# POOL's first weight split held until quarter 1 is normalised, quarter 0's low part ahead of quarter 2's statistics, and score tile 3 of head 15 behind the first turn

**Trace summary.** The page is one execution under the profiler, slowest core; times in us unless marked ns, Lnnn a source line. Parts: engine busy times, 40 slices in busy tenths (PEclk is TensorE's granted clock), DMA queues, the critical chain, the costliest instruction groups (busy, mean ns, idle before and its releaser), DMA issues.

```text
span 293.7 us, 5274 instructions; the slowest of 8 cores (289.8 to 293.7 us)
## 1 busy us (share of the span) xinstructions
PE 282.3 (96%) x1776; PEld 255.6 (87%) x1776; DVE 219.8 (75%) x445; ACT 185.9 (63%) x363; POOL 186.2 (63%) x155
## 2 busy tenths in 40 slices
PE   6599999999999999999999999999999999999995
PEld 6498788879988989898989898989898998899994
DVE  5866788787786868777868777887878686576874
ACT  2245688868685666676675757666665756664452
POOL 2501658592918969696969697979889726481200
PEclk9899999999999999999999999999999999999998
DMA  7930373775745345455555353655252523300002
GB/s 173 273 101 14 100 211 74 185 225 162 200 130 133 94 104 151 107 144 164 117 148 134 96 127 107 188 159 126 72 131 71 130 49 93 89 0 3 0 2 71
DMA packets 19658, 34.23 MB, mean 117 GB/s; under 512 B 4592, under 2 KB 6640, under 8 KB 19632
## 3 DMA queue, kind: packets, MB, share of 16 engines
q1 hardware_dynamic: 19248, 32.92, 42.6%
q0 software_dynamic: 384, 0.98, 1.3%
HBM read 13.70 MB, written 0.52 MB: 48 GB/s over the span
## 4 chain that ended last, share of the span: by engine, by line
PE 87%; DVE 5%; ACT 3%; DMA 1%; issue 1%; POOL 1%; SPq 0%; ACTq 0%; DVEq 0%; POOLq 0%
PE pj L793 43%; PE scores L793 18%; PE z_bank L907 16%; PE scores L939 4%; PE pj L949 2%; DMA arena<-xk 1%; PE scores L875 1%; PE z_bank L892 1%; DVE scores L727 1%; DVE arena L707 1%; DVE probs L736 1%; ACT probsT_hi L635 1%; PE pj L860 1%; ACT k_hi L602 1%; PE scores L812 1%
## 5 line engine op out<-in xcount | busy, mean ns | idle before, releaser
L543 POOL TENSOR_TENSOR probsT_lo<-arena,probsT_hi 128x1024 fp32r<-128x1024 f32 (+3 forms) x60 | 92.3, 1575 | 55.1 <-ACT probsT_hi L635 55.1
L624 ACT ACTIVATE probs<-scores,neg_max 128x256 f32<-128x256 f32 (+3 forms) x60 | 47.7, 796 | 29.2 <-DVE neg_max L727 29.1
L727 DVE CUSTOM_DVE_ANT_0 scores<-scores,hidden_keys 128x256 f32<-128x256 f32 (+1 forms) x64 | 52.6, 824 | 15.1 <-PE scores L793 15.0
L736 DVE STREAM_TRANSPOSE probs<-probs 128x256 f32<-128x256 f32 (+3 forms) x60 | 50.5, 842 | 12.5 <-ACT probs L624 12.4
L635 ACT ACTIVATE probsT_hi<-arena 128x1024 fp32r<-128x1024 f32 (+3 forms) x60 | 42.2, 736 | 0.0
L610 ACT ACTIVATE v_hi<-pj 128x512 fp32r<-128x512 f32 x32 | 19.1, 598 | 32.3 <-PE pj L793 32.3
L793 PE MATMUL pj<-xT_hi,w_qk_hi 128*128 128x512 f32 x96 | 38.0, 396 | 0.1
L793 PE MATMUL pj<-w_v_hi,xT_hi 128*128 128x256 f32 x128 | 37.2, 291 | 0.8 <-DVE k_lo L677 0.3
L793 PE MATMUL pj<-xT_lo,w_qk_hi 128*128 128x512 f32 x96 | 37.7, 393 | 0.0
L793 PE MATMUL pj<-xT_hi,w_qk_lo 128*128 128x512 f32 x96 | 37.4, 389 | 0.0
L793 PE MATMUL pj<-w_v_hi,xT_lo 128*128 128x256 f32 x128 | 36.7, 287 | 0.0
(11 more groups left out here) (112 smaller groups left out, 697.9 us busy)
## 6 DMA issues: line engine op xcount, KB each, us to landing
arena<-probs SPq DMA_DIRECT2D x228, 80.0 KB, 2.1
raw_qkv<-wqkv SPq DMA_DIRECT2D x24, 256.0 KB, 3.1
raw_ff<-w SPq DMA_DIRECT2D x3, 704.0 KB, 4.6
raw_o<-wo SPq DMA_DIRECT2D x8, 256.0 KB, 2.9
raw_ff<-w SPq DMA_DIRECT2D x2, 640.0 KB, 5.4
arena<-xk SPq DMA_DIRECT2D x4, 256.0 KB, 4.8
arena<-probs POOLq DMA_DIRECT2D x12, 80.0 KB, 2.9
stream<-xq SPq DMA_DIRECT2D x1, 512.0 KB, 5.2
```

Of the source, the lines that this page charges most:

```text
L543: gp.tensor_tensor(turned_probs("lo", r), cells_of(turned[h % 2], r), turned_probs("hi", r).bitcast(f32), ALU.subtract).then_inc(pl_done, 1)
L624: sc.activation(cells_of(probs[h % 2][:, :], i), by_cell(src), ACT.Exp, bias=neg_max[:, h, i:i + 1], scale=-1.0, accum_out=row).then_inc(s ...
L727: ve.tensor_tensor_reduce(out=tile, in0=tile, in1=hidden_keys[:, S - keys_of(i):], scale=1.0, scalar=LARGEST, op0=ALU.add, op1=ALU.min, ac ...
L736: ve.transpose(own, own).then_inc(tr_done, 1)
```

**Old kernel.**

| what | value |
|---|---|
| time before, median of 2 | 292.94 us (292.81 to 293.07) |
| profiled execution, its own time | 295.5 us |
| profiled execution, span of its slowest core (core 0) | 293.7 us, granted clock 0.991 |
| spans of cores 1 to 4 | 289.9, 289.8, 289.8, 289.9 us |
| spans of cores 5 to 7 | 291.1, 291.2, 290.7 us |
| busy, core 0 | PE 282.3 us (96%), DVE 219.8 (75%), ACT 185.9 (63%), POOL 186.2 (63%) |
| chain of waits, core 0 | PE 87%, DVE 5%, ACT 3% |
| granted TensorE clock, core 0, 12 to 16 us | 0.57 |
| granted TensorE clock, core 0, 4 to 12 us and 16 to 280 us | 1.00 |

**Computes.**

```python
# x: (4, 1024, 256); W_K, W_Q, W_V: (16, 128, 256); W_O: (256, 2048)
n = layernorm(x)
k, q, v = (einsum('ihd,bpd->biph', W, n) for W in (W_K, W_Q, W_V))
scores = einsum('biph,biqh->biqp', k, q)            # causal mask
attn = softmax(masked / sqrt(128))
x = x + einsum('df,bqf->bqd', W_O, heads(attn @ v))
n = layernorm(x)                                     # then the feed-forward layer
x = x + bitlinear(sigmoid(bitlinear(n, w1)) * bitlinear(n, w2), w3)   # F = 704, weights in -1, 0, 1
```

**Modification.** It adds one wait on POOL, swaps two steps of VectorE's first list, and reorders the first rows of the three lists that cover the last head.

```diff
--- before.py
+++ after.py
@@ -56,9 +56,9 @@
     ("QK", 1, 0), ("QK", 1, 1), ("O", -2, 0), ("QK", 1, 2), ("O", -2, 1), ("V", 0, 1),
 ]
 PE_AFTER = [
-    ("S", 15, 0), ("S", 15, 1), ("AV", 13, 0), ("AV", 13, 1), ("S", 15, 2), ("S", 15, 3), ("AV", 13, 2), ("AV", 13, 3),
-    ("T", 15, 0), ("T", 15, 1), ("O", 13, 0), ("O", 13, 1), ("AV", 15, 0), ("AV", 15, 1), ("T", 15, 2), ("AV", 14, 0),
-    ("O", 15, 0), ("T", 15, 3), ("T", 15, 4), ("AV", 15, 2), ("O", 14, 0), ("T", 15, 5), ("AV", 14, 1), ("AV", 15, 3),
+    ("S", 15, 0), ("AV", 13, 0), ("AV", 13, 1), ("S", 15, 1), ("S", 15, 2), ("AV", 13, 2), ("AV", 13, 3), ("T", 15, 0),
+    ("S", 15, 3), ("T", 15, 1), ("O", 13, 0), ("O", 13, 1), ("AV", 15, 0), ("AV", 15, 1), ("T", 15, 2), ("AV", 14, 0),
+    ("T", 15, 3), ("O", 15, 0), ("T", 15, 4), ("AV", 15, 2), ("O", 14, 0), ("T", 15, 5), ("AV", 14, 1), ("AV", 15, 3),
     ("AV", 15, 4), ("AV", 15, 5), ("L", 4, 0), ("O", 14, 1), ("O", 15, 1), ("UP", 0, 0), ("UP", 0, 1), ("UP", 0, 2),
     ("UP", 0, 3), ("UP", 0, 4), ("UP", 0, 5), ("DN", 0, 0), ("L", 5, 0), ("DN", 0, 1), ("DN", 0, 2), ("DN", 0, 3), ("DN", 0, 4),
     ("UP", 1, 0), ("UP", 1, 1), ("UP", 1, 2), ("UP", 1, 3), ("DN", 0, 5), ("UP", 1, 4), ("UP", 1, 5), ("DN", 1, 0),
@@ -76,15 +76,15 @@
     ("PH", -1, 0), ("QK", 1, 1), ("PH", -1, 1), ("PH", -1, 2), ("QK", 1, 2), ("V", 0, 1), ("PH", -1, 3),
 ]
 ACT_AFTER = [
-    ("S", 15, 0), ("S", 15, 1), ("S", 15, 2), ("S", 15, 3), ("AE", 13, 0), ("T", 15, 0), ("T", 15, 1), ("PH", 14, 0),
-    ("PH", 14, 1), ("PH", 14, 2), ("PH", 14, 3), ("AE", 15, 0), ("T", 15, 2), ("AE", 14, 0), ("T", 15, 3), ("T", 15, 4),
+    ("S", 15, 0), ("S", 15, 1), ("S", 15, 2), ("AE", 13, 0), ("T", 15, 0), ("PH", 14, 0), ("T", 15, 1), ("PH", 14, 1),
+    ("PH", 14, 2), ("S", 15, 3), ("AE", 15, 0), ("PH", 14, 3), ("T", 15, 2), ("AE", 14, 0), ("T", 15, 3), ("T", 15, 4),
     ("T", 15, 5), ("SIG", 0, 0), ("AE", 14, 1), ("AE", 15, 1), ("L", 4, 0), ("UP", 0, 0), ("UP", 0, 1), ("HI", 0, 0),
     ("UP", 0, 2), ("HI", 0, 1), ("UP", 0, 3), ("UP", 0, 4), ("HI", 0, 2), ("UP", 0, 5), ("HI", 0, 3), ("HI", 0, 4), ("L", 5, 0),
     ("UP", 1, 0), ("UP", 1, 1), ("HI", 0, 5), ("HI", 1, 0), ("HI", 1, 1), ("UP", 1, 2), ("UP", 1, 3), ("HI", 1, 2),
     ("HI", 1, 3), ("UP", 1, 4), ("UP", 1, 5), ("HI", 1, 4), ("HI", 1, 5),
 ]
 DVE_BEFORE = [
-    ("N", 0, 0), ("N", 1, 0), ("NA", 0, 0), ("NA", 1, 0), ("N", 2, 0), ("L", 0, 0), ("L", 1, 0), ("N", 3, 0), ("NA", 2, 0),
+    ("N", 0, 0), ("N", 1, 0), ("NA", 0, 0), ("NA", 1, 0), ("L", 0, 0), ("N", 2, 0), ("L", 1, 0), ("N", 3, 0), ("NA", 2, 0),
     ("V", 0, 0), ("NA", 3, 0), ("L", 2, 0), ("V", 0, 1), ("L", 3, 0), ("QK", 0, 0), ("V", 0, 2), ("QK", 0, 1), ("S", 0, 0),
     ("QK", 0, 2), ("S", 0, 1), ("TR", 0, 0), ("S", 0, 2), ("TR", 0, 1), ("S", 0, 3), ("TR", 0, 2), ("V", 0, 3), ("TR", 0, 3),
     ("QK", 1, 0), ("QK", 1, 1), ("S", 1, 0), ("R", 0, 0), ("V", 1, 0), ("V", 1, 1), ("QK", 1, 2), ("S", 1, 1), ("TR", 1, 0),
@@ -96,9 +96,9 @@
     ("AE", -2, 0), ("V", 0, 0), ("R", 0, 0), ("QK", 1, 0), ("QK", 1, 1), ("O", -2, 0), ("QK", 1, 2), ("O", -2, 1),
 ]
 DVE_AFTER = [
-    ("S", 15, 0), ("V", 7, 3), ("S", 15, 1), ("S", 15, 2), ("R", 15, 0), ("S", 15, 3), ("R", 15, 1), ("AE", 13, 0),
-    ("T", 15, 0), ("T", 15, 1), ("O", 13, 0), ("AE", 15, 0), ("O", 13, 1), ("T", 15, 2), ("AE", 14, 0), ("O", 15, 0),
-    ("T", 15, 3), ("T", 15, 4), ("O", 14, 0), ("N", 4, 0), ("T", 15, 5), ("NA", 4, 0), ("AE", 14, 1), ("AE", 15, 1),
+    ("S", 15, 0), ("V", 7, 3), ("S", 15, 1), ("S", 15, 2), ("R", 15, 0), ("AE", 13, 0), ("T", 15, 0), ("S", 15, 3),
+    ("T", 15, 1), ("R", 15, 1), ("O", 13, 0), ("AE", 15, 0), ("O", 13, 1), ("T", 15, 2), ("AE", 14, 0), ("T", 15, 3),
+    ("O", 15, 0), ("T", 15, 4), ("O", 14, 0), ("N", 4, 0), ("T", 15, 5), ("NA", 4, 0), ("AE", 14, 1), ("AE", 15, 1),
     ("L", 4, 0), ("O", 14, 1), ("O", 15, 1), ("UP", 0, 0), ("N", 5, 0), ("UP", 0, 1), ("HI", 0, 0), ("UP", 0, 2), ("HI", 0, 1),
     ("NA", 5, 0), ("UP", 0, 3), ("UP", 0, 4), ("HI", 0, 2), ("HI", 0, 3), ("HI", 0, 4), ("L", 5, 0), ("UP", 0, 5), ("UP", 1, 0),
     ("UP", 1, 1), ("HI", 0, 5), ("HI", 1, 0), ("HI", 1, 1), ("UP", 1, 2), ("UP", 1, 3), ("OUT", 0, 0), ("HI", 1, 2),
@@ -545,6 +545,7 @@
 
             for n in range(XN // 2):
                 norm_scale(n)
+            hold(ln_normed[1], LB)
             split(W_FIRST[0])
             split(W_FIRST[1])
             for n in range(XN // 2, XN):
```

**After the run.** Faster: a run takes 0.51% less time than it did.

The changed kernel takes 291.33 us (median of 9 runs, 291.04 to 291.59) against 292.83 us for the kernel before (median of 8 runs, 292.67 to 293.07). The ratio is 0.9949, with a 95% interval of 0.9938 to 0.9959: 1.5 us faster, with 1.2 to 1.8 us inside the interval. In the profiled execution all eight cores have spans of 289.0 to 289.3 us, where before they had 289.8 to 293.7.

A forecast was written before the change was run, and what follows sets the result against it. TensorE was taken to bound the kernel (87% of the chain of waits), so only gaps in its work could give time: 292.94 - 1.2 (start) - 0.8 (last head) = 290.9 us, range 290.0 to 292.3.

The forecast's parts named there:

- The normalisation stands still while POOL subtracts: At the start, core 0: the second quarter's two normalisations take 2.97 us beside POOL's w_v_lo and w_qk_lo, the first's 0.85.
- The timed runs are not those of core 0: The timed 292.94 us answers to a span of 291.1, core 6, where the normalisation pair took 1.87 us, 1.0 too many.
- The start gains 1.2 us, the difference to cores 1 to 4: Holding w_v_lo back lets V start earlier; cores 1 to 4, spans 289.8 to 289.9, show the kernel without the delay: 1.2 us.
- The last head gains 0.8: Score tile 3 behind head 13's first turn fills TensorE's 0.94 us gap; counted 0.8 us, as the third turn needs tile 3's exponential.
- The way to the slower side: w_v_lo waits on cores without delay, 0.9 us, and the third turn waits for tile 3's exponential, 0.6 us, giving 293.5.

**Why the prediction was right in direction and range, and its gain 0.5 us too large.**

The main cause of the 1.5 us is twofold, and both parts were run alone. Filling TensorE's 0.94 us gap before head 13's output projection with score tile 3 took the kernel from 292.93 to 291.93 us, 1.0 us. Keeping POOL's w_v_lo out of the way of quarter 1's normalisation took it from 292.93 to 292.12 us alone, and to 292.31 together with VectorE's swapped steps: 0.6 to 0.8 us. Forecast were 290.9 us with 0.8 for the last head and 1.2 for the start; measured were 291.33 us. By the traces the last head gives 0.90 us and the start 0.75, together 1.65; the timed 1.5 (1.2 to 1.8) agrees with that. The start was 0.45 us too large and the last head 0.1 too small, so the two errors partly cancelled.

The start is measured below up to a mark near 28 us, the first V product of the second weight group, counted from each core's first normalisation. From the mark to the last head's first score matmul every core of every kernel took 216.9 to 217.0 us.

- *The normalisation stands still while POOL subtracts.* Right. Its row, which holds two instructions, took 1.87 to 1.96 us where one POOL subtraction was under way or came between the two, 2.97 where two did, and 0.88 us on every core once POOL waited. Where POOL came while VectorE was at work, POOL's row grew, from 1.27 to as much as 1.56 us; where it came during the first of the two, both rows grew (1.49 and 1.89 us on one core). So they take turns, one instruction at a time. A variant that put w_qk_lo beside quarter 2's normalisation brought it back (1.69 us instead of 0.88) and cost 0.53 us. The Trainium skill, in "SBUF — State Buffer", section "Who interferes with whom", says that a VectorE instruction with two SBUF inputs contends with a GpSimd one that reads SBUF, and that the order of issue decides which one blocks. The traces agree: the normalisation reads x and the broadcast 1/sqrt(var) from SBUF, while the low part of quarter 0, with one input in PSUM, kept 0.69 us beside w_v_lo.

- *The timed runs are not those of core 0.* Right. I took the 1.8 us between an execution's time and its slowest span, and put the timed kernel before at a span of 291.1, the span of the cores that lost 1.0 us, not of core 0 (293.7). The same 1.8 fits the changed kernel: its other executions have slowest spans of 289.3 to 289.8 us at times of 291.04 to 291.59. Core 0's extra loss was a second collision, with w_qk_lo, and then a low clock: the granted clock was 0.57 from 12 to 16 us after 2.92 us without a matmul, and is 1.00 there in the changed kernel. From the first V matmul to the mark core 0 took 19.22 us, core 6 17.96. The eight timed runs beside the changed kernel (292.67 to 293.07) do not show it, so its removal earned nothing in the median. It bears on the long executions: of 75 timed executions of kernels without POOL's wait 12 took 293.98 to 296.86 us, with a core or two at a lower mean clock, and of 43 with the wait none took more than 292.63. That these 12 had what core 0 had in the trace is likely but not shown, as no trace covers them.

- *The start gains 1.2 us, the difference to cores 1 to 4.* This is the term that was mis-sized: by the traces it is 0.75 us on a delayed core, by the timed runs 0.62 to 0.81. The first V matmul did move by 0.98 us counted from the first normalisation (4.65 to 3.67), but 0.23 us of it were given back before the mark (22.61 to 21.86). On core 6 the two V products used to end just as quarter 2's turn began (11.34 to 14.31, 2.97 us, no idle time); now it is 10.14 to 13.30, 3.16 us, and TensorE waits for quarter 2's normalisation. Its 1/sqrt(var) stands on POOL behind w_v_lo and w_qk_lo. I had priced the wait that vanished and not the next one in line. With POOL waiting for one normalised block instead of two, that normalisation began 0.33 us earlier on two cores and the mark came 0.35 to 0.38 us earlier there, which bears this out. Another part of the 1.2 was no cost of the order of work at all: core 6's first normalisation began at 6.69 us and those of cores 1 to 4 at 5.73 to 6.30, because x landed later there, and a difference of spans holds that too.

- *The last head gains 0.8*: a gap of 0.94 filled, less 0.15 for the third turn of probabilities, which needs tile 3's exponential. Right in both steps, and each a little larger than counted. The gap was 1.15 us in the row of the weight loads; the exponential ends at 255.91 and the third turn starts at 256.14, 0.38 us behind the matmul ahead of it where before it was 0.11, so that about 0.27 us are lost there. What is left is 0.90 us on average of the eight cores, 0.95 on core 6.

- *The way to the slower side*: waiting cores that had no delay would lose 0.9 us, the third turn 0.6, and the time be 293.5. It came only in small. The 0.27 us of the third turn are one part. As for the other, the wait held w_v_lo back on a core that had no delay (its row ended 3.10 us after the first normalisation on core 3 and now ends at 3.51), but there the low part of quarter 0 had been the last to come, so that V kept its 3.66; behind it quarter 2 came later, and the mark went from 21.62 to 21.84, 0.22 us. The number 293.5 does not follow either: 0.9 and 0.6 on top of the forecast 290.9 are 292.4, still faster than before, and on top of 292.94 they are 294.4.

What stays open: whether the swapped steps alone gain the 0.58 us by which their median was lower, as their interval reaches no change; the traces give 0.50 on delayed cores. And the 0.23 us that the changed kernel gives back behind the first V product have not been won back for certain in the time. Waiting for one block instead of two gave 291.07 us; its interval (0.9923 to 0.9956) overlaps that of the changed kernel (0.9938 to 0.9959).

**What to carry to other kernels.**

When an instruction that reads two SBUF tensors on VectorE takes twice its usual time, look for a POOL instruction beside it. Here one short wait on the engine that has slack was cheaper than the collision (0.98 us won at the first V product, 0.23 given back), so count what queues behind that wait. On a program of several cores, where the order of two such instructions hangs on which transfer lands first, the slowest core decides, and the price is the delay on the unlucky ones; compare cores in one profile before reading a single one. Two cures of one delay do not add (0.50 and 0.75 us gave 0.75). And an independent piece of TensorE work put into the time in which the two parts of a product's result are made was worth nearly the whole gap here (0.90 us of 0.94 to 1.15), less what the work moved back made wait.

**What the runs showed of the hardware.**

- The turns between VectorE and POOL come out to 0.02 us: for w_v_lo of 1.27 us, started 1.56, 1.69 and 1.85 us after the first normalisation, the rows took 1.56, 1.41 and 1.27 us, so that they ended at 3.12, 3.10 and 3.12. (The first two are of the kernel before, the third of the one that waits for one block.) The row of quarter 1's normalisation, begun at 1.09, ended at 1.97. If each subtraction is 1.27 us of work, POOL got going some 0.12 us before VectorE's row ended; this is an estimate from these rows.
- Of the instructions compared here only the one with two inputs in SBUF was held up. Statistics of 0.74 us, and low parts of 0.66 to 0.69 us with one of their two inputs in PSUM, kept their length beside POOL subtractions of 1.28 us.
